# Four token groups staged one after another, against three stages that each run over all groups

### Which function is being tuned?

```python
x = x + _L0_xattn_ref(ctx_1024, _layernorm(x))      # DTW path per batch, then a sum of context rows over each path step
x = x + _L0_attn_ref(_layernorm(x), W_in, conv_w, ...)  # Mamba-2: 32 heads of 64, state 64, inner width 2048
x = x + _L0_ffn_ref(_layernorm(x), gate_W, W1, ...)     # 8 experts of width 128 (2 gated per token) and a shared one
# Mamba-2: xz = x @ W_in;  xBC = silu(conv4(xBC));  dt = softplus(dt + bias)
#   h = exp(-exp(A_log) dt) h + dt x B ;  y = h C + D x ;  y = norm_w * rms(y * silu(z)) ;  out = y @ W_out
# FFN: scores = sigmoid(x @ gate_W) * route_scale; top 2, normalised; gelu(x @ W1 + b1) @ W2 + b2, gated, plus the shared expert
```

### What does the change do?

Preparation, tiles and experts become three stages over all four groups, written out without a loop. XT, the time steps and G get a place per group. Output products are copied by ScalarE into a buffer `O` after each sixteen tiles, and X is updated from there in the expert stage. Buffers of the tile stage and of the expert stage lie over each other, so all expert weights (both halves, 18 transfers) are loaded after the last tile. The `carrier` matmuls (one column, ahead of `mix` and `score`) and the `keep_warm` matmuls of preparation go; 26 `keep_warm` matmuls stand ahead of the experts.

```diff
-            for _ in prepare(0):
-                pass
-            mamba(0)
-            with engine.Fori(1, NG) as g:
...
-                parts = prepare(g)
-                experts(g - 1, parts)
-                for _ in parts:
-                    pass
-                mamba(g)
...
-            experts(NG - 1, iter(()))
...
+                sp.wait_ge(sm["o_mm"], MC)
+                sp.wait_ge(sm["ssq"], 1)
+                for e in order:
+                    sp.dma_start(w_up[:, e].bitcast(F32), e_upper[:, e]).then_inc(up_in[e], 16)
+                    sp.dma_start(w_dn[:, e].bitcast(F32), e_lower[e]).then_inc(low_in[e], 16)
...
+                spread(0)
+                for g in range(NG):
+                    expand(g)
+                    if g + 1 < NG:
+                        spread(g + 1)
+                    if g >= 1:
+                        turn_rows(g - 1)
+                    if g >= 2:
+                        project_rest(g - 2)
+                turn_rows(NG - 1)
+                project_rest(NG - 2)
+                score(0)
+                project_rest(NG - 1)
+                for g in range(1, NG):
+                    score(g)
...
+                for k in range(MC + 3):
+                    if k < MC:
+                        project(k)
+                        segments(k)
+                    if 1 <= k <= MC:
+                        turn(k - 1)
+                    if 2 <= k <= MC + 1:
+                        mix(k - 2)
+                    if k >= 3:
+                        output(k - 3)
...
+                for m in range(FE):
+                    g, n = divmod(m, E + 1)
+                    if n == 1 and g == 0:
+                        turn_gate(0)
+                    down(m)
+                    if m + 2 < FE:
+                        hidden(m + 2)
+                    if g + 1 < NG:
+                        if n == 3:
+                            f_turn(g + 1)
+                        if n == 4:
+                            route(g + 1)
+                        if n == 7:
+                            turn_gate(g + 1)
...
+                def take_out(g):
+                    act.wait_ge(sm["o_mm"], CT * (g + 1))
+                    for h in range(2):
+                        ins = act.activation(O[:, GT * g + 2 * h:GT * g + 2 * h + 2, :].rearrange("p n d -> p (n d)"),
+                                             (p_o0, p_o1)[h][:, :], ACT.Copy)
+                    ins.then_inc(sm["o_out"], 1)
...
+                masks(0)
+                masks(1)
+                add_context(0)
+                masks(2)
+                rows(0)
...
+                for g in range(NG):
+                    time_steps_end(g)
+                    bc_conv(g)
+                    if g + 2 < NG:
+                        take_rows(g + 2)
+                    bc_silu(g)
+                    if g + 1 < NG:
+                        time_steps(g + 1)
+                    if g >= 1:
+                        causal(g - 1)
+                causal(NG - 1)
...
+                update(0)
+                f_rows(0)
+                f_take(0)
+                gates(0)
+                for m in range(FE):
+                    g, n = divmod(m, E + 1)
+                    if n == 1 and g == 0:
+                        take_gate(0)
+                    add_expert(m)
+                    if g + 1 < NG:
+                        if n == 1:
+                            update(g + 1)
+                        if n == 2:
+                            f_rows(g + 1)
+                        if n == 3:
+                            f_take(g + 1)
+                        if n == 5:
+                            gates(g + 1)
+                        if n == 7:
+                            take_gate(g + 1)
```

More of the change, by code:

```diff
@@ L724, in buf @@
             return sb("d_" + name, shape, dt)
[L726 to L732, removed]
-        w_tile = buf("w_tile", [P, LR, 2, KC, P], F32R)
[L734 to L769, removed]
+        MC = NG * CT
+        FE = NG * (E + 1)
+        SHARE = E
+        order = [0, SHARE] + list(range(1, E))
+        AL = "p (q t) -> p q t"
+        XT = buf("XT", [P, KC, NG * GN], F32R)
+        XT_low = buf("XT_low", [P, KC, NG * GN], F32R)
+        XF, XF_low = XT, XT_low
+        w_tile = buf("w_tile", [P, LR, 2, KC, P], F32R)
+        dt_ = buf("dt", [P, NG, GT, HEADS])
+        da_s = buf("da_s", [P, NG, 2 * GT, HEADS])
+        G = buf("G", [P, NG, GT, T])
         e_g = buf("e_g", [P, GT, E])
@@ L773, in perceiver @@
         tot = buf("tot", [P, GT])
[L774 to L783, removed]
+        gate = buf("gate", [P, 2, GT, E + 1])
@@ new lines, in perceiver, with mb @@
+        sd_y = buf("sd_y", [P, NT])
+        rs_y = buf("rs_y", [P, NT])
+        O = cr[:, :].rearrange("p r b h d -> p (r b h d)").rearrange("p (n d) -> p n d", d=D)
+        with ExitStack() as mamba_phase:
+            def mb(name, shape, dt=F32):
+                return mamba_phase.enter_context(nc.sbuf_tensor("d_" + name, shape, dt))
+            acc = mb("acc", [P, 2, GB, T])
+            decay = mb("decay", [P, 2, GT, 2, T])
+            M = mb("M", [P, 2, GT, 2, T])
+            y1 = mb("y1", [P, 2, GN])
+            th = mb("th", [P, 2, GN])
+            xc = mb("xc", [P, RING, GN])
+            zs = mb("zs", [P, RING, GN])
+            zth = mb("zth", [P, 2, GN])
+            xd = mb("xd", [P, 2, GT, 2, HD])
+            steps = mb("steps", [P, 2, 2 * GT, 2, T], F32R)
+            yg = mb("yg", [P, 2, GN])
+            ysq = mb("ysq", [P, 2, GN])
+            accq = mb("accq", [P, NG, GN])
+            mask = (xc[:, 0:2].rearrange("p h (b t) -> p h b t", t=T), zs[:, 0:2].rearrange("p h (b t) -> p h b t", t=T))
+            U = y1
+            xg = (yg[:, :, :].rearrange("p h (q d) -> p (h q) d", d=D), ysq[:, :, :].rearrange("p h (q d) -> p (h q) d", d=D))
+            small = th[:, 0].rearrange("p (k q h) -> p k q h", k=4, h=HEADS)
+            small2 = th[:, 1].rearrange("p (k q h) -> p k q h", k=4, h=HEADS)
+            dtv, dtn, dtu, dtl = (small[:, k] for k in range(4))
+            dte, dtd, da = (small2[:, k] for k in range(3))
+            bc_acc = decay[:, 0].rearrange("p q h t -> p (q h) t")
+            bc_th = decay[:, 1].rearrange("p q h t -> p (q h) t")
+            BC = M[0:NS, :].rearrange("p k q h t -> p k (q h) t")
@@ L786, in perceiver @@
         sm = {n: sem("d_" + n) for n in names}
         tile_in = [sem(f"tile_in{k}") for k in range(LR)]
[L788 to L793, removed]
+        up_in = [sem(f"up_in{e}") for e in range(E + 1)]
+        low_in = [sem(f"low_in{e}") for e in range(E + 1)]
         x_ch = lambda c: INNER + P * c
@@ L834, in finished @@
[L834 to L869, removed]
+                        n = (g * GT + k) * PAIR
+                        sp.dma_start(cr[:, k], ctx_tiles[:, n:n + PAIR]).then_inc(ctx_in[k], 16)
+                for k in range(MC):
+                    if k >= LR:
+                        sp.wait_ge(sm["z_proj"], k - LR + 1)
+                    sp.dma_start(w_tile[:, k % LR].bitcast(F32), w_low[k % CT]).then_inc(tile_in[k % LR], 16)
@@ L929, in prepare, with project_rest @@
+                def project_rest(g):
+                    pe.wait_ge(sm["ln_xt_a"], g + 1)
+                    pe.wait_ge(sm["ln_xt_v"], g + 1)
+                    wait(pe, sm["dt_neg"], g)
+                    for t in range(GT):
+                        q = slice(GN * g + P * t, GN * g + P * t + P)
+                        mm = split_products(p_o0[:, HEADS * t:HEADS * t + HEADS],
+                                            lambda k: (XT[:, k, q], XT_low[:, k, q]),
                                             lambda k: (w_in[:, k, PROJ - HEADS:PROJ], w_rest[:, k, REST - HEADS:REST]))
@@ L930, in prepare, with score @@
                     mm.then_inc(sm["dt_logit"], 1)
+                    wait(pe, sm["bc_conv"], g)
                     o = 2 * INNER
-                    mm = split_products(p_s[:, :], lambda k: (w_in[:, k, o:o + 2 * NS], w_rest[:, k, 0:2 * NS]), tokens)
+                    mm = split_products(p_o1[:, :], lambda k: (w_in[:, k, o:o + 2 * NS], w_rest[:, k, 0:2 * NS]), rows_of(g))
                     mm.then_inc(sm["bc_proj"], 1)
-                    yield
-                def output(g, c):
-                    pe.wait_ge(sm["yg_done"], g * CT + c + 1)
+                def score(g):
+                    pe.wait_ge(sm["bc_ready"], g + 1)
+                    wait(pe, sm["g_ready"], g)
+                    if g == 0:
+                        pe.wait_ge(sm["mask_ready"], NG)
+                    for b in range(GB):
+                        mm = pe.matmul(p_t[T * (b % 2):T * (b % 2) + T, T * (b // 2):T * (b // 2) + T],
+                                       lhsT=BC[:, 0, b, :], rhs=BC[:, 1, b, :], start=True, stop=True)
+                    mm.then_inc(sm["g_mm"], 1)
@@ new lines, in segments, with turn @@
+                def segments(k):
```

(281 more changed lines are left out.)

635 lines of the change are left out of this document (221 added, 414 removed).

### Where does the old version spend its time?

How to read it: one execution, slowest core, us unless ns; L and a number is a source line. 1 busy time by engine, 2 the same in 40 slices (tenths; PEclk the granted TensorE clock), 3 DMA queues, 4 the chain that set the end, 5 groups by cost and what they waited for, 6 DMA issues and landing times.

```text
span 968.6 us, 16698 instructions
## 1 busy us (share of the span) xinstructions
PE 734.4 (76%) x5582; PEld 589.0 (61%) x5582; DVE 727.8 (75%) x1692; ACT 350.1 (36%) x634; POOL 473.7 (49%) x395
## 2 busy tenths in 40 slices
PE   4990000000799999997999989889998987999897
PEld 3770000000577887786888768668886776888676
DVE  5555999999669887739888755898884669888634
ACT  3662111000044444334444414444441354444223
POOL 3003324000027998215799812459993135999513
PEclk9996555555989999879999988999998799999989
DMA  5549857100621111014111201321110011111002
GB/s 182 182 146 226 222 128 244 55 14 0 230 75 45 45 44 67 1 34 151 45 45 45 67 3 34 120 66 45 45 59 22 23 44 55 45 45 67 1 23 66
DMA packets 79459, 73.92 MB, mean 76 GB/s; under 512 B 23177, under 2 KB 62098, under 8 KB 79250
## 3 DMA queue, kind: packets, MB, share of 16 engines
q1 hardware_dynamic: 62018, 57.21, 19.7%
q10 hardware_dynamic: 17360, 15.63, 5.2%
HBM read 58.48 MB, written 13.11 MB: 74 GB/s over the span
## 4 chain that ended last, share of the span: by engine, by line
PE 54%; issue 8%; DVE 8%; POOL 2%; DMA 1%; ACT 1%; SPq 0%; DVEq 0%; POOLq 0%; ACTq 0%
PE bank L941 12%; PE bank L889 8%; PE bank L890 8%; PE bank L891 8%; PE bank L995 4%; PE bank L967 3%; PE bank L980 2%; DVE d_acc L1366 2%; PE bank L204 2%; PE bank L1073 1%; DVE X L1472 1%; PE bank L914 1%; PE bank L1078 1%; PE bank L1075 1%; PE bank L1074 1%
## 5 line engine op out<-in xcount | busy, mean ns | idle before, releaser
L1366 DVE SCALAR_TENSOR_TENSOR d_acc<-bank,cw,d_acc 128x504 f32<-128x504 f32 (+2 forms) x192 | 140.9, 734 | 57.8 <-ACT d_acc L1135 53.1
L204 PE MATMUL bank<-w_in,later 128*128 128x512 f32 x178 | 49.0, 420 | 167.1 <-DVE junk L581 167.1
L204 PEld LDWEIGHTS bank<-w_in,later 128*128 128x128 f32 x178 | 34.7, 200 | 176.9 <-issue 169.3
L1254 POOL TENSOR_TENSOR d_hh_low<-d_th,d_hh_up 128x256 fp32r<-128x256 f32 x72 | 52.0, 744 | 182.8 <-ACT d_th L1190 182.8
L1207 POOL TENSOR_TENSOR d_steps<-d_da_s,tri 128x1024 fp32r<-128x1024 f32 x64 | 126.3, 1976 | 29.1 <-DVE d_da_s L1338 29.1
L941 PE MATMUL bank<-w_out,d_yg 128*128 128x256 f32 x512 | 131.7, 403 | 2.3 <-POOL d_yg L1227 2.3
L889 PE MATMUL bank<-d_XT,w_in 128*128 128x512 f32 x264 | 119.2, 451 | 11.4 <-DVE d_acc L1366 11.2
L1218 POOL TENSOR_TENSOR d_M<-d_decay,d_G 128x512 f32<-128x512 f32 x64 | 97.0, 1516 | 33.9 <-DVE d_G L1411 18.7
L941 PEld LDWEIGHTS bank<-w_out,d_yg 128*128 128x128 f32 x512 | 95.6, 196 | 20.4 <-POOL d_yg L1227 3.5
L890 PE MATMUL bank<-d_XT_low,w_in 128*128 128x512 f32 x264 | 107.9, 409 | 0.0
L891 PE MATMUL bank<-d_XT,d_w_tile 128*128 128x512 f32 x256 | 103.0, 402 | 0.0
(11 more groups left out here) (209 smaller groups left out, 1687.0 us busy)
## 6 DMA issues: line engine op xcount, KB each, us to landing
cr<-in_ctx_dram SPq DMA_DIRECT2D x32, 512.0 KB, 4.7
d_w_tile<-w_low SPq DMA_DIRECT2D x64, 256.0 KB, 2.6
d_e_tile<-e_lower SPq DMA_DIRECT2D x36, 256.0 KB, 2.6
cr<-in_L_attn_W_in_dram ACTq DMA_DIRECT2D x16, 256.0 KB, 5.6
w_low<-cr ACTq DMA_DIRECT2D x16, 256.0 KB, 5.1
e_upper<-cr ACTq DMA_DIRECT2D x9, 256.0 KB, 2.1
e_lower<-cr ACTq DMA_DIRECT2D x9, 256.0 KB, 2.6
w_e<-e_upper SPq DMA_DIRECT2D x1, 2304.0 KB, 12.0
```

What stands on the lines that cost most here:

```text
L204: pe.matmul(p_y1[:, :], lhsT=later[:, :], rhs=w_in[:, 0, 0:512], start=True, stop=True)
L1366: ins = v.scalar_tensor_tensor(a, p_x[:, :].rearrange(AL, t=T)[:, :, 0:T - back], cw[:, c, k:k + 1], a, ALU.mult, ALU.add)
```

### How long did it take before?

| what | value |
|---|---|
| span of the profiled execution, beside the timed median | 968.6 us, 969.42 us |
| busy: PE, DVE, ACT, POOL | 734.4, 727.8, 350.1, 473.7 us |
| PE busy in 300 to 330 us and in 750 to 780 us | 30.00 and 29.21 us, granted clock 1.00 and 0.83 |
| PE busy in 780 to 810 us | 23.39 us, granted clock 0.92 |
| VectorE, one addition of an expert's rows to X (L1472) | 477 ns, 4 per pass |
| VectorE, prepare: masks (L1297, L1300) | 747 and 746 ns, 2 each per group |
| context added (L1306), norm statistics (L1270, L1273) | 414, 413 and 156 ns, 4 each per group |
| normalised rows (L1280), B and C (L1356) | 443 ns x 4, 1873 ns x 2 per group |
| split of the transposed rows (L1288 to L1291) | 680 to 691 ns, 3 per group |
| convolution of B and C (L1347) | 731 ns, 3 per group |

### What happened to the run time?

The edit saved 1.6% of the run time.

The changed kernel took 951.12 us, the median of four runs, against 968.09 us: a ratio of 0.9842 (95% interval 0.9813 to 0.9871). Measured again beside the last experiment it took 953.02 us against 970.05 us, 0.9825 (0.9801 to 0.9850). It is 17 us faster where 48 were forecast, and 951 us lies just above the range of 897 to 948.

A forecast was written before the change was run, and what follows sets the result against it. TensorE was taken to bound the tiles, nothing to be full between groups, and VectorE to bound preparation. Preparation ending near 365 us, tiles 410, lead-in 21, 36 passes 119 and last store 5 gave 920 us, range 897 to 948.

The forecast's parts named there:

- the length of an expert pass: Expert stage: 3.3 us a pass because VectorE's added work exceeds its slack; 36 passes, 119 us.
- between two runs of tiles nothing is full: Before the change, between groups' tiles: no engine full; passes, preparation and refilling take 73 us per group, 220 us for three.
- VectorE's slack: Expert passes: 9 x (3.03 - 1.91) = 10 us per group, against about 13 us of added VectorE work.
- The 3.03 us from which it started: Expert passes: the interval at which they repeat when nothing else is on VectorE.
- VectorE at 22 us per group: Preparation stage: VectorE bounds four pipelined groups, 4 x 22 us plus waits for ScalarE and start, 114 us.
- The 174.4 us: Before the change, one group's last output product to the next's: sixteen tiles take 101.2 us, other work 73.
- The tiles: Tile stage, bound by TensorE: 64 tiles at 6.33 us and 5 us to drain, 410 us.
- The lead-in to the experts: Between the last tile and the expert passes: stays once instead of recurring per group, 21 us.
- The rival the forecast named: Preparation and passes: neither pipelines, 4 x 32 = 128 us and 4.4 us a pass, 974 us in all; slower 0.08.

The follow-up runs named there:

- the last experiment: Four runs of 16 tiles and the one-column matmul ahead of each mix, both put back in the changed kernel: 972.19 us, 1.0022 of the kernel before.

### Why was the prediction wrong in size, though not in direction?

**The main cause of the outcome.** The kernel is 17 us faster because the tiles of the four groups now run without emptying the pipeline between groups, and because each tile lost a one-column matmul. With these two undone and everything else of the change kept, the kernel took 972.2 us, against 953.0 us as changed and 970.1 us before, on one chip. The emptying alone is most of it: put back by itself it gave 968.9 us. The other parts of the change, which reorder far more of the program, gave nothing together.

**Why the rest gave nothing.** This is read from the lengths of stages in one trace of each kernel, and not from a run. Before, 64.1 us passed from a middle group's last output product to the next group's first convolution step (567.65 to 631.74 us), and in them lay the lead-in to the experts, nine passes and the whole preparation of the next group, interleaved. After, the same group pays 40.1 us for its passes and (115.4 - 31.7) / 3 = 27.9 us more for preparation that nothing covers (115.4 us for four groups, 31.7 for the first one before): 68 us. What the lead-in saves by happening once was paid back in these two places.

One part of the rest probably did win time, the loop that is gone. In the kernel before, the chain has at the end of the first group's tiles, which stand ahead of the loop, and at the end of the next two groups, where the loop turns:

```profile
386.58 3.79 PE bank L941 x16
...
556.94 3.51 issue
...
561.48 6.17 PE bank L941 x16
...
731.82 3.23 issue
```

At both turns TensorE stands more than 3 us in a wait that the profile doesn't name, and the sixteen output products behind it take 6.17 and 5.91 us at a granted clock of 0.6, instead of 3.79. From first convolution step to last output product the four groups took 105.8, 111.8, 110.3 and 105.9 us, 434 in all against 402 after. Beside the 19 us of the two parts above, the two turns are worth some 10 us by these lengths, an estimate. The kernel with both parts undone has no loop either and was still 2 us behind, so the new order of preparation and experts may have cost about 12 us. No run put the loop back alone: how these two share out is not shown.

**The step that failed: the length of an expert pass.** The forecast held that between two runs of tiles nothing is full, counted VectorE's extra work against VectorE's slack and came to 3.3 us a pass, 119 us for 36. It was 154.9 us, 4.3 a pass; that is 36 us, while the whole forecast was off by 31. The trace before already had TensorE nearly full there, 57.97 of 64.01 us (6.4 of them clock-keeping matmuls), and VectorE at 45.06 (stretch, its length, then busy us and instructions of PE, PEld, DVE, ACT and POOL, granted clock, DMA share, GB/s):

```profile
567.65:631.66 64.01, 57.97 (x339) 47.60 (x338) 45.06 (x114) 24.04 (x36) 17.13 (x20) 0.92 0.19 62
```

TensorE bounds the passes: with the next group's preparation left out it was busy in 28.75 of 28.75 us of a group, VectorE in 14.7. The assumed 3.3 us was what a pass costs with nothing beside it (28.75 / 9 = 3.2, at a lower clock 3.4), and that run took 919 us, where the forecast had 920. The 3.03 us from which it started came from the last group's later passes, which have no bias products and no preparation beside them.

On top of the bare pass come two costs that the forecast left out:
- The next group's own products on TensorE: two transposes per token tile, 24 routing products and the turn of the gates. With ScalarE's wait, told next, moved out of the way, TensorE was still busy 34.8 us per group instead of 28.8 to 30.3, and the kernel took 936.4 us instead of the 919.1 without any preparation: 17 us, nearly 6 per group. The added products themselves fill about 4.6 us of that (1.3, 2.7 and 0.6 us in the trace); the rest, idle time and clock, was not taken apart.
- ScalarE's place in its order. It asked for the square root of the next group's variance before the fourth pass's Gelus, and stood 6.8 to 9.8 us until VectorE had the statistics; in the group looked at, TensorE ran dry for 2.8 us. Asking one pass later took 936.4 us against 951.1 and 953.0: 15 to 17 us, about 5 per group.

The Trainium skill, page "ScalarE: Activation LUTs", section "What ACT_TABLE_LOAD costs", gives about 1283 ns for the load and about 1380 ns for a drain, 2.66 us for every switch. The trace has the load, 1.28 us, and no drain: the Gelu starts at 849.05 us, 0.01 us after the load that began at 847.76 us. So the four loads of a group are 5.1 us on ScalarE, and the long stand beside them is a wait on VectorE.

**Where the sum was right, in part by luck.** Preparation was forecast at 114 us and took 115.4. The reason given, VectorE at 22 us per group, held only in part: VectorE was busy 70 of the 115 us, 17.5 per group. Of the 22, two instructions for B and C were counted at 1.87 us each, a mean over the whole kernel before; in the new preparation they take 0.68. What made up for it was not in the sum. In the first half TensorE's context products are on the chain too: 6.28 us for the first 32 records, at a granted clock of 0.58, where a middle group of the kernel before took 3.65 us at 1.00 behind its extra matmuls. The whole preparation ran at a mean clock of 0.62, the first group's before at 0.95; whether the clock-keeping matmuls that the change drops there would have paid was not tried.

The 174.4 us that the forecast read between two groups' last output products mix the start of a pair of tiles with that of a single tile. Ends to ends they are 177.3, 174.3 and 170.5 us, 174.0 in the mean, so nothing hung on it.

**Where it was off the other way.** The tiles were forecast at 64 x 6.33 + 5 = 410 us and took 402.3, since each was shorter by 0.1 us (the one-column matmul) and the filling of the pipeline cost less. The lead-in to the experts was forecast at 21 us and took 24.1: sums of squares of all groups are formed at once (4.24 us of products instead of 1.03). Together they make up 5 of the 36 us.

**The rival the forecast named** was slower by 5 us if neither stage overlapped, with passes at 4.4 us. The passes did come to 4.3, but with TensorE busy 142 of 155 us and not with VectorE's work bare; preparation and tiles did better than that case assumed (115 us against 128, 402 against 410), which kept the kernel ahead.

### What carries over to other kernels?

Work that is moved between the steps of a loop is priced on every engine it touches, and against the engine that is busiest there: sum each engine's time per turn, with the small products of the moved work. Then read each in-order engine's list for an instruction that waits for a slower one's later work with ready work behind it; one square root, one pass too early, cost 15 us. When stages are pulled apart, count what the interleaving used to hide: here the unbroken tile stage won 19 us with its shorter tiles, and everything else together lost 2.

### What did the runs show of the hardware?

The granted clock fell while TensorE was busy throughout. After the shared expert's bias products (9 rows by 256 columns, 0.62 us a pair of records) the changed kernel's trace has, in stretches of two us (stretch, its length, busy us and instructions of PE, PEld, DVE, ACT and POOL, granted clock, DMA share, GB/s):

```profile
842.00:844.00 2.00, 2.00 (x7) 1.33 (x8) 1.44 (x5) 0.00 (x0) 0.00 (x0) 0.73 0.00 0
844.00:846.00 2.00, 2.00 (x9) 1.81 (x8) 1.97 (x6) 0.00 (x0) 0.00 (x0) 0.50 0.00 0
846.00:848.00 2.00, 2.00 (x13) 1.82 (x12) 1.97 (x10) 0.54 (x2) 0.00 (x0) 0.91 0.00 0
```

A clock of 0.50 is the lower of the two levels, 1.2 of 2.4 GHz. It doesn't fall every time: with the next group's work left out, one group had 0.94 and 30.27 us, the next 1.00 and 28.75 us with the same products. That the bias products are the reason was not tried; 1.5 us per group is what a fall cost there.

A matmul of a single column was not free in a full TensorE: it started 0.10 us ahead of its successor, and a tile took 6.32 us with it and 6.23 without.

In the kernel before, TensorE stood 3.51 and 3.23 us where its loop turned, and ran the next products at a granted clock of 0.6. At the loop's entry, after the same tiles, it didn't stand.
